# Decayed attention on eight cores: scores computed twice, decay folded into queries and keys

## The chip, the cores and the metric

The kernel runs as one program on the 8 cores of one Trainium2 chip. Cores 0 to 3 are one die and compute the first batch, cores 4 to 7 the other. No core sends data to another. The metric is the device time of the slowest core, in microseconds (us), as the median of several runs.

## What is computed

Two transformer-like layers follow each other on 2 batches of 1024 tokens with 128 channels; only the first layer's attention is touched. It has 16 heads of 8 channels, no mask, and a decay that multiplies the scores before the softmax:

```
q, k, v = (h @ W.T + b).reshape(B, T, 16, 8)      # B, T = 2, 1024
scores  = einsum('bqhd,bkhd->bhqk', q, k) * 8 ** -0.5
decay   = exp(-alpha * abs(query - key))          # alpha = 0.01
out     = softmax(scores * decay) @ v
```

The products of queries and keys have to come out near float32, so each of q and k is split into three bf16 parts whose sum it is, and eight of the nine products of parts are stacked along the contraction: 8 x 8 = 64 rows a head.

## The kernel before

Each core has all 1024 tokens of its batch through the attention (only the second layer cuts tokens among the cores). The stages are blocks with a barrier of all engines between them: layer norm (lines 344 to 500), `head_projections` (q, k, v, their bf16 parts, and the stores of the parts to device memory by SyncE, lines 640 and 641), `decayed_attention`, and then the stages behind it, which the change leaves alone.

`decayed_attention` works through 128 units, each one head with one block of 128 queries against all 1024 keys; the order is group of 4 heads, then 8 query blocks, then the 4 heads of the group. The order on each engine is the order of the code, and only counts of semaphores join the engines. For unit `k`:

- TensorE: `scores(k)` (line 749), two products of 128x128 by 512 columns in bf16 (queries stationary; two heads are stacked on the 128 rows, and the keys of the other head are zeros in `kpad`), written into bank 0 or 1.
- VectorE (line 827): multiplies the 1024 scores by the matching slice of the table `t.decay`, writes them to `t.weighted` and takes their maximum.
- GpSimd (line 730): negates the maximum, one column.
- ScalarE (line 862): exponential of the 1024 values with the negated maximum as bias.
- TensorE: `turn(k)` (line 762), eight 128x128 transposes, keys to the rows, in two halves.
- VectorE `copy_a` (line 811) and ScalarE `copy_b` (line 844): copy a half each, 128x512, out of PSUM to `t.probsT`.
- TensorE: `values` (line 781), for one key block of the pair of query blocks before, four heads on four column groups of 32, 256 columns, in float32 (two instructions a head). A ninth column of ones in `vstat` gives the softmax sums.

ScalarE saves the value sums of a pair from PSUM to `m.raw` (`save`, line 849). TensorE's order in a round is transposes of `k`, scores of `k + 3`, one key block of values. GpSimd copies the values of a group (line 724). At the start, SyncE and GpSimd load the parts back from device memory, replicated over the rows (`load_queries`, line 655; `load_keys`, lines 663 and 665). Ahead of that, in the projection stage, GpSimd fills `kpad` and `vstat` (lines 593 to 595) while VectorE casts and subtracts to make the parts (lines 615 to 621).

## Time and profile before

| | us |
|---|---|
| median of 3 runs (672.12 to 673.33) | 672.95 |
| the profiled execution's own time | 674.51 |
| its span (slowest core, core 7) | 672.7 |
| spans of the eight cores | 666.9 to 672.7 |

Busy shares of the span: TensorE 81%, VectorE 73%, ScalarE 61%, GpSimd 23%. The page shows them in 40 slices of 16.8 us; the attention runs from the end of the third slice into the 19th. A row of a table of groups gives the line, the engine, the operation, output and input with shapes and count, then the busy time and the mean duration, then the engine's idle time ahead of such instructions and what ended it. PE is TensorE, PEld its weight loads, DVE VectorE, ACT ScalarE, POOL GpSimd, SP SyncE; a q behind the name is the engine's queue of instructions that do no arithmetic. Rows of a timeline have start, duration, engine, line, operation and, in brackets, idle time ahead and its releaser. The granted TensorE clock is a share of 2.4 GHz: 1.00 or 0.50.

### The profile page before, as it was taken

The page shows a single profiled execution, that of the slowest core. Times are in us where ns is not written, and L with a number is a line of the kernel's source. Part 1 is how long each engine was busy: PE and PEld are TensorE (multiplying, and loading weights), DVE is VectorE, ACT ScalarE, POOL GpSimd, SP SyncE. Part 2 cuts the span into 40 slices and gives each one's busy share as a digit, 9 for nine tenths or more (in the row PEclk, how much of TensorE's full clock was granted, in tenths as well). Part 3 has the DMA queues.
Part 4 walks back from the last instruction along what each step waited for, and adds up shares of the span by engine and source line. Part 5 has one row for each costly group of instructions (what it writes and reads, how often), then busy time and mean ns, then how long its engine had stood idle before and what let it go on. Part 6 is the DMA issues. An engine that isn't in the chain of part 4 may idle for free. (4 is left out here: it accounts for less than half of the span.)

```text
span 672.7 us, 9323 instructions; the slowest of 8 cores (666.9 to 672.7 us)
## 1 busy us (share of the span) xinstructions
PE 545.5 (81%) x3270; PEld 310.8 (46%) x3270; DVE 488.7 (73%) x966; ACT 411.4 (61%) x607; POOL 152.4 (23%) x219
## 2 busy tenths in 40 slices
PE   2719999999999999997449987996996527776798
PEld 2406565665655656565315654623543111111476
DVE  3738999999999999983645548455666989997432
ACT  3428888888888888884532323405845767775542
POOL 1520101101110110116001117000230147886100
PEclk9958999999999999999658996996995855555599
DMA  8341001000100000000000000000007000000000
GB/s 249 105 113 60 5 2 33 31 1 2 44 21 1 1 2 1 1 2 1 1 0 0 1 0 0 2 0 0 0 1 251 36 0 1 0 0 0 0 1 8
DMA packets 4856, 16.50 MB, mean 25 GB/s; under 512 B 1298, under 2 KB 1426, under 8 KB 4426
## 3 DMA queue, kind: packets, MB, share of 16 engines
q1 hardware_dynamic: 4090, 15.52, 7.1%
q0 software_dynamic: 720, 0.40, 0.3%
q8 instruction: 26, 0.43, 0.3%
q14 instruction: 20, 0.16, 0.1%
HBM read 14.20 MB, written 1.70 MB: 24 GB/s over the span
## 5 line engine op out<-in xcount | busy, mean ns | idle before, releaser
L827 DVE CUSTOM_DVE_ANT_0 attention_arena<-bank,attention_arena 128x1024 f32<-128x1024 f32 x128 | 156.2, 1221 | 26.8 <-PE bank L749 25.0
L862 ACT ACTIVATE attention_arena<-attention_arena,small 128x1024 f32<-128x1024 f32 x128 | 146.5, 1145 | 11.6 <-POOL small L730 10.7
L762 PE MATMUL bank<-ident,attention_arena 128*128 128x128 f32 x1024 | 142.5, 282 | 0.9 <-ACT attention_arena L862 0.9
L762 PEld LDWEIGHTS bank<-ident,attention_arena 128*128 128x128 f32 x1024 | 112.3, 142 | 53.1 <-issue 37.2
L844 ACT ACTIVATE attention_arena<-bank 128x512 f32<-128x512 f32 x128 | 76.3, 596 | 44.1 <-PE bank L762 44.1
L749 PE MATMUL bank<-attention_arena 128*128 128x512 bf16 x256 | 77.9, 387 | 18.3 <-DMA attention_arena<-q_parts 18.3
L811 DVE COPY attention_arena<-bank 128x512 f32<-128x512 f32 x128 | 87.9, 687 | 6.1 <-PE bank L762 6.1
L730 POOL TENSOR_SCALAR small<-small 128x1 f32<-128x1 f32 x128 | 26.6, 208 | 231.5 <-DVE small L827 231.5
L781 PE MATMUL bank<-attention_arena 128*32 128x256 f32 x1024 | 77.2, 389 | 0.6 <-ACT raw L849 0.6
L781 PEld LDWEIGHTS bank<-attention_arena 128*32 128x32 f32 x1024 | 22.8, 108 | 48.2 <-issue 44.8
L2032 POOL TENSOR_TENSOR mixer_arena<-mixer_arena 128x1024 f32<-128x1024 f32 x16 | 37.5, 2346 | 21.1 <-ACT mixer_arena L1975 21.1
L1986 ACT ACTIVATE bank<-mixer_arena 128x1024 f32<-128x1024 f32 x32 | 35.7, 1115 | 8.3 <-DVE mixer_arena L2016 8.3
L1948 PE MATMUL bank<-mixer_arena,ident 128*128 128x512 f32 x32 | 33.2, 1139 | 8.1 <-POOL mixer_arena L2041 8.0
L1939 PE MATMUL bank<-mixer_arena,sel_n 96*128 96x512 bf16 x32 | 16.5, 620 | 24.7 <-DVE mixer_arena L1998 13.6
L749 PEld LDWEIGHTS bank<-attention_arena 128*128 128x128 bf16 x256 | 25.1, 99 | 21.6 <-issue 20.1
L2010 DVE CUSTOM_DVE_ANT_0 mixer_arena<-bank,mixer_arena 128x768 f32<-128x768 f32 x32 | 29.4, 955 | 2.5 <-POOL mixer_arena L2032 0.2
L1566 POOL TENSOR_TENSOR scaled_low<-ffn_tile,scaled_high 128x512 fp32r<-128x512 f32 x8 | 10.3, 1290 | 75.4 <-ACT scaled_high L1627 75.4
L1350 ACT ACTIVATE scaled_n_high<-ffn_tile 128x512 fp32r<-128x512 f32 x16 | 10.1, 632 | 28.2 <-DVE ffn_tile L1322 28.1
L1322 DVE TENSOR_TENSOR ffn_tile<-ffn_n,bank 128x512 f32<-128x512 f32 x16 | 10.9, 688 | 19.3 <-PE bank L1241 19.3
L2209 ACT ACTIVATE ex_tmp<-bank,late 128x256 f32<-128x256 f32 x36 | 15.1, 470 | 14.5 <-PE bank L2165 14.3
L2244 DVE TENSOR_TENSOR ex_tmp<-ex_tmp,bank 128x512 f32<-128x512 f32 x16 | 10.3, 684 | 18.7 <-PE bank L2177 18.2
L1975 ACT ACTIVATE mixer_arena<-bank 128x1024 f32<-128x1024 f32 x16 | 16.4, 1024 | 10.9 <-PE bank L1939 10.8
(345 smaller groups left out, 898.2 us busy)
## 6 DMA issues: line engine op xcount, KB each, us to landing
late<-exp_w SPq DMA_DIRECT2D x1, 4694.5 KB, 16.7
ffn_tile<-ffn_w SPq DMA_DIRECT2D x1, 3072.0 KB, 18.8
attention_arena<-q_parts SPq DMA_DIRECT2D x32, 48.0 KB
attention_arena<-k_parts SPq DMA_DIRECT2D x13, 96.0 KB
att_tile<-att_w SPq DMA_DIRECT2D x1, 1037.0 KB, 8.5
q_parts<-attention_arena SPq DMA_DIRECT2D x3, 256.0 KB, 2.6
k_parts<-attention_arena SPq DMA_DIRECT2D x3, 256.0 KB, 3.5
xC<-x_channels SPq DMA_DIRECT2D x1, 512.0 KB, 6.6
```

Of the source, the lines that this page charges most:

```text
L730: nc.gpsimd.tensor_scalar(negm[:, slot:slot + 1], rowmax[:, slot:slot + 1], -1.0, None, ALU.mult).then_inc(z.negmax, 1)
L749: mm = nc.tensor.matmul(score[u % 2][:, h * SUP:(h + 1) * SUP], t.qpair[:, g % 2, u // 2, i * P:(i + 1) * P], t.kpad[:, g % 2, u, h * SUP: ...
L762: mm = nc.tensor.transpose(bank[:, j * P:(j + 1) * P], t.weighted[:, u, (k0 + j) * P:(k0 + j + 1) * P], m.ident[:, :])
L781: mm = nc.tensor.matmul(pv[32 * h:32 * (h + 1), :], t.vstat[:, g % 2, kb, h, :], t.probsT[:, pair % 2, h, kb, :, :].rearrange("p i q -> p ...
L811: nc.vector.tensor_copy(t.probsT[:, pair % 2, u, 0:KB, i % 2, :], turnA[k % 2].rearrange("p (k q) -> p k q", q=P)).then_inc(z.copiedA, 1)
L827: nc.vector.tensor_tensor_reduce(t.weighted[:, u, :], score[u % 2][:, :], t.decay[:, start:start + T], 1.0, NEG, ALU.mult, ALU.max, rowmax ...
L844: nc.scalar.activation(t.probsT[:, pair % 2, u, KB:QB, i % 2, :], turnB.rearrange("p (k q) -> p k q", q=P), ACT.Copy).then_inc(z.copiedB, 1)
L862: nc.scalar.activation(t.weighted[:, u, :], t.weighted[:, u, :], ACT.Exp, bias=negm[:, slot:slot + 1]).then_inc(z.exped, 1)
L1948: nc.tensor.matmul(y, m.ident[:, :], t.g_read[:, n % 2, :, :].rearrange("p h t -> p (h t)"), start=False, stop=n == DS - 1, skip_group_che ...
L1986: nc.scalar.activation(dA[h][:, :], t.span[:, h, :], ACT.Exp, scale=t.A[:, h * DS + n:h * DS + n + 1]).then_inc(z.decayed, 1)
L2010: nc.vector.tensor_tensor_reduce(g, dA[h][:, 0:LEAD], g, 1.0, 0.0, ALU.mult, ALU.add, t.carry[:, at:at + 1]).then_inc(z.folded, 1)
L2032: nc.gpsimd.tensor_tensor(t.g[:, n % GB, 1, :], t.Bs[:, n % BB, :], t.u[:, 1, :], ALU.mult).then_inc(z.pool_driven, 1)
```

## The change

In softmax(scores * decay) the weights are needed twice in different forms: queries on the rows for the maximum, and keys on the rows for the value products. Before, the second form is the transpose of the first. The change computes the second form anew for the key blocks that don't hold the diagonal, by a second set of score products with keys on the output rows.

- The work is cut into 16 chunks of 8 units (two query blocks by four heads). The decayed scores with queries on the rows are still made for all 1024 keys (VectorE, with the maximum), but only the 256 columns of the chunk's own two key blocks are used further: GpSimd subtracts the maximum from them in place (`lower`), and TensorE transposes them (`turn`), 16 transposes a chunk.
- For the other six key blocks (`across`) the decay exp(-alpha * |i - j|) is a product of a factor of the query and one of the key, and both are folded into copies of q and k (`t.factors`, `t.prod`, made once) that are split into three bf16 parts again: six products of parts, 48 rows, and three rows that carry the negated maximum (`lines`, transposed by `turn_lines`, copied beneath the queries by `put_lines`), times ones in the keys: 51 rows. So the product gives the decayed score less the maximum. Key blocks that are far off need a further power of two, multiplied into the keys by GpSimd (`scale`): 18 of 24 blocks in four chunks. `spread` copies the three rows to the second side's queries in two of four chunks.
- ScalarE takes the exponential straight from PSUM to `t.probsT`, for 128x512 at a time (`exps`), through three PSUM tiles of one bank half each. The copies `copy_a` and `copy_b` are gone. Steps run behind the units by `LAG` = 10, value products by two steps more.
- The plain scores lie on two row halves of 64 (one head's 512 keys each) in place of two stacked heads, and the far products on two row halves too, one pair of heads each. Weights of q, k and their biases are reordered (`t.by_row`) so that two heads' channels lie together.
- VectorE saves the value sums from PSUM (`save`), once a chunk.
- New work ahead: GpSimd prepares the factors beside layer norm and projections (`attention_constants`, `fold_factors`); ScalarE, VectorE and GpSimd make the folded parts at the start of the attention's block, SyncE stores them (6 transfers) and loads them (12 transfers), and does so for each further group of heads (12 loads).

```diff
+def fold_factors(m, pool):
+
+
+    nc, t, step = m.nc, attention_tiles(m), m.pool.on(pool)
+    nc.gpsimd.memset(t.kf_pairs, TWO_ONES)
+    nc.gpsimd.memset(t.vstat[:, :, :, :, :], 0.0)
+    factors = m.raw[:, :, :].rearrange("p n q -> p (n q)")[:, 0:4 * SIDE]
+    step(nc.gpsimd.tensor_scalar(factors, factors, m.r("alpha"), None, ALU.mult))
+    pairs = t.rho[:, 2:8].rearrange("p (c i) -> p c i", i=2)[:, :, 0]
+    for x, s, rho, sign in ((0, 0, pairs, ALU.add), (0, 1, pairs, ALU.subtract),
+                            (1, 0, t.rho[:, 1:7], ALU.subtract), (1, 1, t.rho[:, 2:8], ALU.add)):
+        n = 3 if x == 0 else 6
+        tile = t.factors[:, x, s, :].rearrange("p (c i) -> p c i", c=n)
+        nc.gpsimd.tensor_tensor(tile, tile, rho.unsqueeze(2).broadcast_to([P, n, SIDE // n]), sign)
...
-            nc.gpsimd.memset(t.kpad[:, :, :, :], 0.0)
-            nc.gpsimd.memset(t.vstat[:, :, :, :, :], 0.0)
-            nc.gpsimd.memset(t.vaug[:, :, :, HD:HD + 1], 1.0)
+            fold_factors(m, pool)
...
-                sp.dma_start(m.q_parts[a].rearrange("h d t -> (h d) t"), parts[0][a]).then_inc(m.part_stored[a], 16)
-                sp.dma_start(m.k_parts[:, a], parts[1][a]).then_inc(m.part_stored[a], 16)
-
-
-
-PART_STORED = 16 * 2
-QUERIES, KEYS = 16 * NPART, 16 * 2
-
-
-def load_queries(m, sp, t, g, h, parts=range(NPART)):
+                sp.dma_start(m.q_parts[:, a].rearrange("x d q t -> x (d q) t"), parts[0][a]).then_inc(m.part_stored[a], 16)
+                for s in range(NSUP):
+                    sp.dma_start(m.k_parts[:, s, a].rearrange("x d q t -> x (d q) t"),
+                                 sup(parts[1][a], s)).then_inc(m.part_stored[a], 16)
...
+def key_order(c):
+
+
+    return [2 * c, 2 * c + 1] + list(range(2 * c)) + list(range(2 * c + 2, QB))
+
+
+def far_side(c, j):
+
+
+    return 0 if j < 2 * c else 1
+
+
+def needs_scaling(c, j):
+
+
+    return j < 2 * c - 1 or j > 2 * c + 2
...
+    LAG, AHEAD, BEHIND = 10, 2, 2
...
+            for a, made in enumerate((z.half1, z.half2, z.half3)):
+                for x in range(2):
+                    sp.wait_ge(made, x + 1)
+                    sp.dma_start(m.qk_folded[x, :, a].rearrange("x d q s t -> x (d q) (s t)"),
+                                 t.parts[:, x, a].rearrange("p s t -> p (s t)")).then_inc(m.folded_stored, 16)
+            sp.wait_ge(m.folded_stored, FOLDED_STORED)
+            for e in range(2):
+                load_folded(m, sp, t, 0, e)
...
+            pool.wait_ge(z.constants, POWERS)
+            step(nc.gpsimd.tensor_copy(t.power.rearrange("p s c j -> p (s c j)"), t.far16))
+            for e in range(2):
+                step(nc.gpsimd.memset(t.power[KT * e:KT * e + LINE, :, :, :], 1.0))
+            for x in range(2):
+                pool.wait_ge(z.half2, x + 1)
+                nc.gpsimd.tensor_tensor(t.parts[:, x, 2], t.prod[:, x], t.parts[:, x, 1], ALU.subtract).then_inc(z.half3, 1)
+
+            def lower(k):
+                pool.wait_ge(z.weighted, k + 1)
+                nc.gpsimd.tensor_scalar(own(k), own(k), t.rowmax[:, k % 32:k % 32 + 1], None, ALU.subtract).then_inc(z.lowered, 1)
...
+                maxima = t.negmax.rearrange("p (i e q) -> p e q i", i=2, e=2)
+                rest = t.rest8.rearrange("p (e q i) -> p e q i", e=2, q=2)
+                part = lambda e, a: t.lines[:, c % 2, :, :, KT * e + a]
+                for e in range(2):
+                    ins = nc.gpsimd.tensor_copy(part(e, 0), maxima[:, e])
+                step(ins)
+                for e in range(2):
+                    ins = nc.gpsimd.tensor_tensor(rest[:, e], maxima[:, e], part(e, 0), ALU.subtract)
+                step(ins)
+                for e in range(2):
+                    ins = nc.gpsimd.tensor_copy(part(e, 1), rest[:, e])
+                step(ins)
+                for e in range(2):
+                    ins = nc.gpsimd.tensor_tensor(part(e, 2), rest[:, e], part(e, 1), ALU.subtract)
+                ins.then_inc(z.lines_ready, 1)
...
+                n = scaled_before[b]
+                for e in range(2):
+                    pool.wait_ge(m.folded_loaded[e], FOLDED_LOADED * (g + 1))
+                if n >= SCALED:
+                    user = scaled_before.index(n - SCALED + 1) - 1
+                    pool.wait_ge(z.filled, tile_of(user, 1) + 1)
+                side = far_side(c % 4, j)
+                at = j * P if side == 0 else (j - 2) * P
+                nc.gpsimd.tensor_scalar(t.scaled[:, n % SCALED], t.kf[:, g % 2, :, side, at:at + P],
+                                        t.power[:, side, c % 4, j:j + 1], None, ALU.mult).then_inc(z.keys_scaled, 1)
...
+            for k in range(UNITS + LAG):
+                if k % 32 == 1 and k < UNITS:
+
+                    g = k // 32
+                    after(pool, z.pv_done, QB * 4 * (g - 1))
                     nc.gpsimd.tensor_copy(t.vstat[:, g % 2, :, :, 0:HD + 1],
                                           t.vaug[:, :, g * HG:(g + 1) * HG, :]).then_inc(z.v_ready, 1)
-
-                slot = k % 8
-                pool.wait_ge(z.weighted, k + 1)
-                after(pool, z.exped, k - 7)
-                nc.gpsimd.tensor_scalar(negm[:, slot:slot + 1], rowmax[:, slot:slot + 1], -1.0, None,
-                                        ALU.mult).then_inc(z.negmax, 1)
+                if k < UNITS:
+                    lower(k)
+                    if k % CHUNK == CHUNK - 1:
+                        lines(k // CHUNK)
+                if 0 <= k - LAG + 2 < UNITS:
+                    scale(k - LAG + 2)
+                if k - LAG >= 0 and (k - LAG) % QB == 3:
+                    spread((k - LAG) // QB, k)
...
+            def turn(b, s, c, e):
+
+                after(pe, z.emptied, tile_of(b, e) - 2)
+                tile = tiles[tile_of(b, e) % 3]
+                for q in range(2):
+                    for i in range(2):
+                        k = CHUNK * c + HG * i + 2 * e + q
+                        pe.wait_ge(z.lowered, k + 1)
+                        mm = nc.tensor.transpose(tile[:, (2 * q + i) * P:(2 * q + i + 1) * P],
+                                                 own(k)[:, s * P:(s + 1) * P], m.ident[:, :])
+                mm.then_inc(z.filled, 1)
...
+                after(pe, z.emptied, tile_of(b, 1) - 2)
+                for q in range(2):
+                    for e in range(2):
+                        rows = slice(KT * e, KT * e + FOLDED)
+                        mm = nc.tensor.matmul(tiles[tile_of(b, e) % 3][:, q * 2 * P:(q + 1) * 2 * P], keys[rows, q, :],
+                                              t.qf[rows, g % 2, q, side, at:at + 2 * P], start=True, stop=True)
+                        if q == 1:
+                            mm.then_inc(z.filled, 1)
...
+            for k in range(UNITS + LAG + BEHIND):
+                if 0 <= k - LAG < UNITS:
+                    weights(k - LAG)
+                if k + AHEAD < UNITS:
                     scores(k + AHEAD)
-                if not first:
-                    values(k)
-            for k in range(len(units), len(units) + 2 * HG + 1):
-                values(k)
+                if 0 <= k - LAG - BEHIND:
+                    values(k - LAG - BEHIND)
...
+            def save(c):
+                dve.wait_ge(z.pv_done, QB * (c + 1))
+                nc.vector.tensor_copy(m.raw[:, 2 * c:2 * c + 2, :].rearrange("p n q -> p (n q)"), pv).then_inc(z.raw_saved, 1)
...
+                nc.vector.tensor_tensor_reduce(weighted(k), score[k % 2][:, :], t.decay[:, start:start + T], 1.0, NEG,
+                                               ALU.mult, ALU.max,
+                                               t.rowmax[:, k % 32:k % 32 + 1]).then_inc(z.weighted, 1)
+                if k % QB == (QB - 1 + LAG + BEHIND) % QB and k >= QB - 1 + LAG + BEHIND:
+                    save((k - LAG - BEHIND) // QB)
...
+            def exps(b):
+                c, s = divmod(b, QB)
+                for e in range(2):
+                    after(act, z.pv_done, b + 1 - PROBS)
+                    act.wait_ge(z.filled, tile_of(b, e) + 1)
+                    nc.scalar.activation(t.probsT[:, b % PROBS, e].rearrange("p q t -> p (q t)"),
+                                         tiles[tile_of(b, e) % 3], ACT.Exp).then_inc(z.emptied, 1)
+
+            def put_lines(c):
+
+                act.wait_ge(z.filled, lines_tile(c) + 1)
+                side = 1 if c % 4 == 0 else 0
+                at = (c % 4 - 1 + side) * 2 * P
+                for e in range(2):
+                    rows = slice(KT * e, KT * e + LINE)
+                    ins = nc.scalar.activation(t.qf[rows, (c // 4) % 2, :, side, at:at + 2 * P],
+                                               tiles[lines_tile(c) % 3][rows, :].rearrange("p (q t) -> p q t", q=2), ACT.Copy)
+                ins.then_inc(z.emptied, 1)
...
-                nc.scalar.activation(t.weighted[:, u, :], t.weighted[:, u, :], ACT.Exp,
-                                     bias=negm[:, slot:slot + 1]).then_inc(z.exped, 1)
-                if k:
-                    copy_b(k - 1)
-                pair, at = divmod(k, 2 * HG)
-                if at == SAVED_AT and pair >= 2:
-                    save(pair - 2)
...
+            act.wait_ge(m.folded_stored, FOLDED_STORED)
+            for b in range(UNITS):
+                exps(b)
+                if b % QB == 0:
+                    put_lines(b // QB)
```

## Rows read from the trace of the kernel before

**Rows 1.** Timeline, projection stage to the first scores: start, duration, instruction, idle before.

```profile
18.93 6.92 POOL L593 MEMSET attention_arena<- 128x8192 bf16 x1 [12.99 <-POOLq L477]
...
21.78 4.36 DVE L615 CAST attention_arena<-attention_arena 128x512 bf16<-128x512 f32 x1 [4.37 <-ACT attention_arena L602]
...
25.80 2.09 POOL L594 MEMSET attention_arena<- 128x2048 f32 x1
...
33.81 0.52 SPq L641 DMA_DIRECT2D k_parts<-attention_arena  x1
...
34.87 9.66 SPq L655 DMA_DIRECT2D attention_arena<-q_parts  x12
...
46.49 2.00 PE L749 MATMUL bank<-attention_arena 128*128 128x512 bf16 x4 [16.25 <-DMA attention_arena<-q_parts]
```

**Rows 2.** Timeline, end of the attention, columns as in rows 1.

```profile
302.65 0.29 POOL L546 TENSOR_SCALAR_AFFINE_SELECT causal<-causal 128x128 f32<-128x128 f32 x1 [0.16 <-POOL sel_e L545]
...
309.84 0.38 ACT L849 ACTIVATE raw<-bank 128x256 f32<-128x256 f32 x1 [3.86 <-PE bank L781]
```

**Rows 3.** Busy by stretches: stretch, length, PE, PEld, DVE, ACT, POOL, clock, DMA, GB/s.

```profile
200.00:250.00 50.00, 50.00 (x454) 29.95 (x450) 45.58 (x76) 41.12 (x54) 5.58 (x26) 1.00 0.01 2
```

**Rows 4.** The page's costliest groups: count | busy, mean ns | idle before.

```profile
L827 DVE CUSTOM_DVE_ANT_0 attention_arena<-bank,attention_arena 128x1024 f32<-128x1024 f32 x128 | 156.2, 1221 | 26.8 <-PE bank L749 25.0
...
L862 ACT ACTIVATE attention_arena<-attention_arena,small 128x1024 f32<-128x1024 f32 x128 | 146.5, 1145 | 11.6 <-POOL small L730 10.7
...
L844 ACT ACTIVATE attention_arena<-bank 128x512 f32<-128x512 f32 x128 | 76.3, 596 | 44.1 <-PE bank L762 44.1
...
L811 DVE COPY attention_arena<-bank 128x512 f32<-128x512 f32 x128 | 87.9, 687 | 6.1 <-PE bank L762 6.1
...
L730 POOL TENSOR_SCALAR small<-small 128x1 f32<-128x1 f32 x128 | 26.6, 208 | 231.5 <-DVE small L827 231.5
```

**Rows 5.** Timeline of one unit in the steady loop, columns as in rows 1.

```profile
152.07 0.86 PEld L762 LDWEIGHTS bank<-ident,attention_arena 128*128 128x128 f32 x8 [0.41 <-issue]
...
152.90 0.21 PEld L749 LDWEIGHTS bank<-attention_arena 128*128 128x128 bf16 x2
...
153.21 0.60 ACT L844 ACTIVATE attention_arena<-bank 128x512 f32<-128x512 f32 x1 [0.39 <-PE bank L762]
...
153.53 0.16 PEld L781 LDWEIGHTS bank<-attention_arena 128*32 128x32 f32 x8 [0.42 <-issue]
...
154.10 0.86 PEld L762 LDWEIGHTS bank<-ident,attention_arena 128*128 128x128 f32 x8 [0.41 <-issue]
```

**Rows 6.** Groups by line and shape, engine POOL, columns as in rows 4.

```profile
L2032 POOL TENSOR_TENSOR mixer_arena<-mixer_arena 128x1024 f32<-128x1024 f32 x16 | 37.5, 2346 | 21.1 <-ACT mixer_arena L1975 21.1
...
L2041 POOL TENSOR_TENSOR mixer_arena<-mixer_arena 128x512 f32<-128x512 f32 x16 | 20.3, 1268 | 2.0 <-issue 2.0
...
L2232 POOL TENSOR_SCALAR ex_tmp<-ex_tmp 128x512 f32<-128x512 f32 x2 | 3.0, 1520 | 9.1 <-ACT ex_tmp L2209 9.0
...
L724 POOL COPY attention_arena<-attention_arena 128x288 f32<-128x288 f32 x4 | 1.8, 449 | 0.0
```

**Rows 7.** DMA issues of the whole span: count, KB each, median us to landing.

```profile
k_parts<-attention_arena SPq DMA_DIRECT2D x3, 256.0 KB, 3.5
...
attention_arena<-k_parts POOLq DMA_DIRECT2D x3, 32.0 KB, 7.2
```

**Rows 8.** Busy by stretches, TensorE alone: stretch, length, busy, clock, DMA, GB/s.

```profile
52.00:54.00 2.00, 2.00 (x9) 0.50 0.28 77
...
56.00:58.00 2.00, 2.00 (x16) 1.00 0.18 64
...
315.00:320.00 5.00, 3.52 (x19) 1.00 0.00 0
...
565.00:570.00 5.00, 3.91 (x6) 0.50 0.00 0
```

More of the change, by code:

```diff
@@ L524, in attention_tiles @@
+    t.a128, t.n1, t.r1 = (take(1) for _ in range(3))
+    t.far = take(2 * 4 * 8)
+    t.far16 = take(4 * 8).bitcast(BF16)
+    t.power = take(2 * 4 * 8).rearrange("p (s c j) -> p s c j", s=2, c=4)
+    t.rowmax = take(32)
+    t.negmax, t.rest8 = take(8), take(8)
+    t.bias = take(2)
     assert at <= ar.shape[1], at
     return t
+HELD, PROBS, SCALED = 2 * (HG - 1) * 2 * P + T, 3, 4
 def attention_constants(m, pool):
     nc, t, step = m.nc, attention_tiles(m), m.pool.on(pool)
+    nc.gpsimd.tensor_copy(m.ident16[:, :], m.ident[:, :])
+    nc.gpsimd.memset(t.vaug[:, :, :, HD:HD + 1], 1.0)
+    nc.gpsimd.memset(t.lines[:, :, :, :, :], 0.0)
@@ new lines, in attention_constants, with product_and_sum @@
+    step(nc.gpsimd.tensor_scalar(t.n1, t.a128, 1.0 / LN2, ROUNDER, ALU.mult, ALU.add))
+    step(nc.gpsimd.tensor_scalar(t.n1, t.n1, ROUNDER, None, ALU.subtract))
+    def product_and_sum(out, a, scale, b):
+        step(nc.gpsimd.tensor_scalar(t.term[:, 0:a.shape[1]], a, scale, None, ALU.mult))
+        step(nc.gpsimd.tensor_tensor(out, t.term[:, 0:a.shape[1]], b, ALU.add))
+    product_and_sum(t.r1, t.n1, -LN2_HIGH, t.a128)
+    product_and_sum(t.r1, t.n1, -LN2_LOW, t.r1)
+    step(nc.gpsimd.tensor_scalar(t.steps, t.index, t.r1, None, ALU.mult))
@@ new lines, in turn_lines @@
+            def turn_lines(c):
+                pe.wait_ge(z.lines_ready, c + 1)
+                after(pe, z.emptied, lines_tile(c) - 2)
+                tile = tiles[lines_tile(c) % 3]
+                for q in range(2):
+                    for i in range(2):
+                        mm = nc.tensor.matmul(tile[:, (2 * q + i) * P:(2 * q + i + 1) * P], t.lines[:, c % 2, q, i, :],
+                                              m.ident16[:, :], start=True, stop=True)
+                mm.then_inc(z.filled, 1)
@@ L817, in _ @@
+            for x in range(2):
+                dve.wait_ge(z.half1, x + 1)
+                nc.vector.tensor_tensor(t.prod[:, x], t.prod[:, x], t.parts[:, x, 0], ALU.subtract).then_inc(z.folded, 1)
+            dve.wait_ge(z.constants, GATES)
             gates = m.rowg[:, 0:2 * E]
@@ L835, in _ @@
+                if k % QB == (QB - 1 + LAG + BEHIND) % QB and k >= QB - 1 + LAG + BEHIND:
+                    save((k - LAG - BEHIND) // QB)
+            for c in range((UNITS - LAG - BEHIND) // QB, NCH):
+                save(c)
         @block.scalar
         def _(act):
[L837 to L845 removed]
@@ new lines, in _ @@
+            nc.scalar.preload_act_table(ACT.Exp)
+            for x in range(2):
+                for s in range(2):
+                    nc.scalar.activation(t.factors[:, x, s], t.factors[:, x, s], ACT.Exp, scale=-1.0).then_inc(z.constants, 1)
+            nc.scalar.activation(t.far16, t.far, ACT.Exp, scale=-LN2).then_inc(z.constants, 1)
+            for x in range(2):
+                act.wait_ge(z.folded, x + 1)
+                nc.scalar.activation(t.parts[:, x, 0], t.prod[:, x], ACT.Copy).then_inc(z.half1, 1)
@@ L870, in _ @@
-            save(PAIRS - 2)
-            save(PAIRS - 1)
+            nc.scalar.activation(m.rowg[:, 0:2 * E], m.row[:, at:at + 2 * E], ACT.Exp, scale=-1.0).then_inc(z.constants, 1)
+            for x in range(2):
+                act.wait_ge(z.folded, 2 + x + 1)
+                nc.scalar.activation(t.parts[:, x, 1], t.prod[:, x], ACT.Copy).then_inc(z.half2, 1)
+            act.wait_ge(m.folded_stored, FOLDED_STORED)
+            for b in range(UNITS):
+                exps(b)
+                if b % QB == 0:
+                    put_lines(b // QB)
```

377 lines of the change are left out of this document (239 added, 138 removed).

## The prediction

> **What bounds the kernel now.** I read the busy table by stretches first: one stretch, the decayed attention, is 264 us of the 672.7 us span. The first score product starts at 46.49 us [rows 1], the last value sum is saved at 309.84 us and 0.38 us later the stage is over at 310.2 us [rows 2]. The stretch 200 to 250 us shows TensorE busy throughout, at the full 2.4 GHz (granted clock 1.00) [rows 3]. The costliest groups give the price of one unit (one head, 128 queries, 1024 keys) on the other engines [rows 4]: VectorE 1.22 (decay and maximum) + 0.69 (copy) = 1.91 us, ScalarE 1.15 (exponential) + 0.60 (copy) = 1.74 us, GpSimd 0.21 us. The timeline of one unit shows the period and who sets it [rows 5]: the weight loads of the transposes start at 152.07 and again at 154.10 us, so 2.03 us a unit. Within it TensorE spends 0.83 us on eight transposes, 0.63 us on the two 512-column score products (152.90 to 153.53), 0.57 us on the value products, drains at both switches of shape included. No engine holds TensorE up there, so the loop is TensorE-bound, with VectorE 0.12 us behind. 128 units by 2.03 us = 260 us. I sum against the profiled execution, 674.5 us; the median of the runs is 673.0, so 1.5 us comes off at the end.
>
> **What the change does to TensorE, ScalarE and VectorE.** A step now handles one key block of a chunk (8 units); there are 128 steps. Six of eight steps compute the scores a second time, keys on the output rows, instead of transposing them: four products of 51 rows by 256 columns, lying two by two on different row halves. The scores of line `scores(k)` also lie on two row halves. No row here shows two row halves; the nearest is [rows 5], where the value products of four heads lie on four column groups and eight of 256 columns take 0.57 us. I take the halves as running side by side: 0.32 us for the scores and 0.32 for the far products, with 0.63 each as the upper end (no gain from halves). A far step then costs TensorE 0.32 + 0.32 + 0.57 = 1.21 us. The two transposing steps cost 0.83 + 0.32 + 0.57 = 1.72, one of them 0.3 more for the maxima lines. ScalarE: two exponentials of 128x512 at the 0.60 us of [rows 4], plus two small copies in each chunk (0.15 a unit) = 1.35. VectorE: 1.22 plus one 128x256 save in eight units (about 0.4, from 0.69 for 512 columns) = 1.27. The save that moves to VectorE queues behind the unit's decay product and ahead of the next; only the value sums of the next chunk wait for it, four steps of slack away. A third bound is the handing over of the three PSUM tiles: `across` waits until the first exponential of the step before is done; from there 0.1 (estimate) + 0.32 for the products + 0.28 from last transposing load to ScalarE's start (152.93 to 153.21 [rows 5]) + 0.60 = 1.3 us. A chunk is 6 x 1.33 + 1.72 + 2.0 = 11.7 us, 1.47 us a unit. If the row halves don't overlap it is 1.7.
>
> **GpSimd is what I expect to be late next.** Its 0.21 us a unit becomes three kinds of work, and the price that decides is a one-tensor multiply or subtract of 128x256 (`lower`, one per unit; `scale`, 18 per 32 units). The trace has this form with one column, 0.21 us [rows 4], and with 512 columns, 1.52 us [rows 6]: by the straight line between, 0.86 us for 256. Bounds: below, a copy's price, 0.45 us for 288 columns [rows 6], so 0.42; above, 0.86 + 0.21 = 1.07, if fetching the scalar from a tile costs as much as a small instruction of its own. I take 0.86, since it is the same operation, and the two-tensor form (1.27 us for 512 columns) is also nearer to it than to the copy. Per chunk, `lines` is nine tiny instructions by 0.21 and four waits on itself of about 0.1 (0.16 in [rows 2]): 2.3 us. `spread` is one copy of 512 columns a chunk on average, about 0.65 (0.45 for 288, and 1 ns an element as in the 2048-column memset, 2.09 us [rows 1]). The copy of the values is 0.45 a group. Sum over 32 units: 32 x 0.86 + 18 x 0.86 + 4 x 2.3 + 4 x 0.65 + 0.45 = 55.3 us, 1.73 us a unit. That is above TensorE's 1.47 and below today's 2.03. Beside the attention's VectorE work I charge no contention: GpSimd's 128x1024 products take 2.35 us on average over the mixer's 16 instances, less than twice the 1.27 of half the columns [rows 6], beside VectorE operations that read one operand from PSUM as the decay product does.
>
> The Trainium skill ("GPSIMD Engine Reference", section 4.1 Engine selection) speaks for the low price: one-input work on GpSimd is "roughly line-rate". The 1.52 us row speaks against it; by that rule the time would be that of the second case below.
>
> **The start.** Beside the layer norm GpSimd gets about 7 us of fills, three copies and sixteen tiny dependent steps; I count them at nothing, since GpSimd idles there for 12.99 us before 18.93 [rows 1]; if that cover is gone it is 2 us. In the projection stage GpSimd now has, in place of 6.9 + 2.1 + 0.6 us of fills: two fills 3.1 + 2.1, a scaling of 3072 columns 0.21 + 3071 x 2.57 ns = 8.1, four two-tensor products of 768 columns by 1.8 (between 1.27 for 512 and 2.35 for 1024), 1.3 of small ones: 22 us. VectorE's four casts wait for GpSimd's running instruction: the first took 4.36 us and ended when the long fill did, 26.14 against 25.85 [rows 1]. Each cast adds its 0.4, so GpSimd ends at about 42 us and the casts delay the third parts' stores from 33.8 to about 40. The six stores become nine, 0.5 us more on SP's queue. The first score waits for keys that GpSimd fetches: today a store lands 3.5 us after issue and the second of a pair of key transfers 7.2 us after its own [rows 7]. So it moves by the stores' delay plus one more pair, from 46.5 to 54 us.
>
> Then comes new work. ScalarE makes the factors and halves, VectorE the folded products; GpSimd's two remainders of 1536 columns (0.19 + 1536 x 2.1 ns = 3.4 us each) end at about 61 us, and `lower(0)` sits behind them on its queue. Last stores land at 65.5, the twelve transfers that read them back are issued by 73.5 (0.65 each, between the 0.52 of one store and the 9.66 for twelve loads [rows 1]) and landed by 76. GpSimd waits for them in its own loop at unit 11 (`scale`), with `lower` of all later units queued behind. VectorE and TensorE run ahead to unit 11 only. So the loop is released at 77 us with 116 units of GpSimd's work left.
>
> **The end.** 116 x 0.86 + 15 x 2.3 + 66 x 0.86 + 16 x 0.65 + 1.4 = 203 us: the last lines are ready at 280. Eight steps of TensorE and ScalarE follow, 11.7 us, then 2 us to the last save: 294 us against 310.2. Gain 16 us, 658.3 us profiled, 657 as a median. What follows is unchanged.
>
> **The rivals.**
> *TensorE and ScalarE hold the loop.* If the one-tensor form at 256 columns costs a copy's 0.42, GpSimd needs 1.04 a unit and the chain of PSUM tiles decides: 77 + 126 x 1.47 + 2 = 264, gain 46, 627. For it: the copy row. Against: the 1.52 us row, same operation.
> *GpSimd is dearer (slower than before).* The sum holds 182 instructions of that form after the release and 10 before. At 1.07 us each they add 192 x 0.21 = 40 us: 697. It turns slower above 0.86 + 16.2 / 192 = 0.94 us. For it: neither a scalar from a tile nor bf16 data shows on GpSimd's one-tensor form, and every handover may add to it. Against: the 1- and 512-column rows fix the slope.
> *The clock falls.* Today TensorE is nearly never idle at 2.4 GHz [rows 3]; then it streams perhaps two thirds of the time. In the mixer it is busy 3.91 of 5 us and stays at 1.2 GHz; at 315 us it is busy 3.52 of 5 and keeps 2.4 [rows 8]. It starts the loop at 1.2 GHz. At that level a unit costs 2.3 to 2.75 us, take 2.5: 77 + 315 + 5 = 397, 760. Against: at 1.2 GHz TensorE would be the bound and never idle, and today it was busy all of 52 to 54 us at 1.2 and had 2.4 from 56 us on [rows 8].
> *Row halves run one after the other.* TensorE 1.7 a unit, still under GpSimd's 1.73: no change of the forecast, but it would take 30 us of the first rival's gain.
>
> The Trainium skill ("TensorEngine Tiling (Array Packing)", section Key Properties) says that changing the tiling mode drains TensorE. The drains are in the 0.57 and 0.83 us of [rows 5]; a third switch in two of eight steps would cost by it some 0.15 us each, which GpSimd's 1.73 covers.
>
> **How the numbers follow.** Forecast 657, chance 0.48, its own range 645 to 669 (0.80 to 0.92 us for the form, start 5 us either way). First rival 0.22, second 0.22 (675 to 700), clock 0.06, the rest 0.02. The range, 624 to 698, takes in the first two. Measured differences under 0.2% can't be told from none. Faster: 0.45 of the forecast's, the first rival's 0.22 and 0.01 = 0.68; same: 0.03 from each of forecast and second rival = 0.05; slower 0.27.
>
> **What would show it.** GpSimd busy over 90% between 90 and 270 us, its 128x256 form at 0.86 us, and TensorE's and VectorE's waits ending on it; VectorE's decay product idle before each instance for 0.4 us. Wrong if that form is under 0.7 us (then TensorE or ScalarE wait on each other through the tiles), if the granted clock in the loop is under 0.9, or if the first exponential of a far step starts much before or after 76 us.

## The result and the profile after

| | us |
|---|---|
| before, median of 4 runs (672.12 to 673.44) | 673.14 |
| after, median of 4 runs (723.87 to 726.18) | 725.12 |
| ratio, 95% interval | 1.077 (1.075 to 1.080) |
| span of the profiled execution (slowest core, core 5) | 722.7 |

The change makes the kernel 7.7% slower; the forecast was 657, faster. Now and then an execution is some per cent longer whatever the kernel, the cores of one die then showing a lower granted clock: ratios leave such executions out, and the medians given here are moved by them by at most 0.5 us. The attention ends at 359.9 us where it ended at 310.2 [rows 2], and what follows takes as long as before (722.7 - 359.9 = 362.8 us, before 362.5). So the 50 us arise in the projection stage and the attention.

The timeline of the projection stage and the start (start, duration, instruction, idle time ahead with its releaser), against [rows 1]; L703 is VectorE's subtraction of 512 columns, L701 its cast:

```profile
20.72 1.80 POOL L607 MEMSET attention_arena<- 128x2048 f32 x1
...
22.50 8.21 POOL L609 TENSOR_SCALAR raw<-raw,row 128x3072 f32<-128x3072 f32 x1
22.84 6.70 DVE L703 TENSOR_TENSOR attention_arena<-attention_arena 128x512 f32<-128x512 f32 x1
...
30.80 6.88 POOL L615 TENSOR_TENSOR raw<-raw,attention_arena 128x768 f32<-128x768 f32 x4
31.04 1.83 DVE L703 TENSOR_TENSOR attention_arena<-attention_arena 128x512 f32<-128x512 f32 x1
...
38.00 0.69 DVE L703 TENSOR_TENSOR attention_arena<-attention_arena 128x512 f32<-128x512 f32 x1
...
44.17 1.90 SPq L731 DMA_DIRECT2D k_parts<-attention_arena  x2
...
62.16 1.04 PE L983 MATMUL bank<-attention_arena 64*128 64x512 bf16 x4 [32.71 <-DMA attention_arena<-k_parts]
...
79.14 0.75 SPq L773 DMA_DIRECT2D attention_arena<-qk_folded  x1
...
94.45 0.93 POOL L935 TENSOR_SCALAR attention_arena<-attention_arena 128x256 bf16<-128x256 bf16 x1 [12.16 <-DMA attention_arena<-qk_folded]
```

VectorE's subtraction (L703) starts 0.34 us after GpSimd's scaling (L609), takes 6.70 us beside it and ends at 29.54, 1.2 us before the scaling does by the records of GpSimd, which are rough; beside the two-tensor additions it takes 1.83, and 0.69 once these are over. In the kernel before, GpSimd only had fills there, and the same subtraction took 0.69 us beside the fill that runs from 25.80 to 27.89 [rows 1]:

```profile
26.17 0.69 DVE L617 TENSOR_TENSOR attention_arena<-attention_arena 128x512 f32<-128x512 f32 x1
```

The first score comes at 62.16. GpSimd's loop, which waits for the folded loads, goes on at 94.45; I call this the release.

The steady loop by stretches (stretch, length, busy us of PE, PEld, DVE, ACT, POOL with counts, granted clock, DMA share, GB/s), against [rows 3]:

```profile
150.00:200.00 50.00, 36.85 (x364) 16.05 (x366) 28.45 (x50) 29.46 (x54) 39.39 (x67) 0.90 0.11 34
200.00:250.00 50.00, 38.02 (x380) 16.20 (x372) 29.51 (x52) 29.40 (x54) 40.11 (x68) 0.90 0.19 57
250.00:300.00 50.00, 36.97 (x382) 16.04 (x378) 29.71 (x54) 29.42 (x54) 41.41 (x71) 0.93 0.00 1
```

No engine is busy throughout. TensorE, 50 of 50 us before, has 37 to 38, and GpSimd, which should have had over 45, has 39 to 41. Some of the waits between release and end say who waits for whom (engine, line, waited for: us in all, times, longest):

```profile
DVE raw L1077 <- PE bank L1059: 81.7, 16, 11.3
PEld bank L1034 <- POOL attention_arena L935: 55.5, 39, 3.9
DVE attention_arena L1104 <- PE bank L983: 53.4, 25, 11.3
POOL attention_arena L897 <- DVE attention_arena L1104: 41.8, 15, 5.2
```

VectorE waits 81.7 us in 16 `save`s (L1077) for value products (L1059). The last two of these waits, 11.3 and 8.2 us, stand behind the last decay product and hold up no unit; the 14 inside the loop are 62.1 us, 3.3 to 5.6 each. GpSimd's `lower` (L897) waits 41.8 us for decay products (L1104). The timeline shows how the one makes the other, and ahead of it another stall: TensorE's far products (L1034) wait 3.65 us for the scaled keys (L935), which GpSimd makes only after `lines`:

```profile
208.35 0.13 PEld L1034 LDWEIGHTS bank<-attention_arena 51*128 51x128 bf16 x4 [3.65 <-POOL attention_arena L935]
...
211.37 0.93 POOL L935 TENSOR_SCALAR attention_arena<-attention_arena 128x256 bf16<-128x256 bf16 x1
...
212.17 0.39 PE L983 MATMUL bank<-attention_arena 64*128 64x512 bf16 x2
212.27 0.92 POOL L897 TENSOR_SCALAR attention_arena<-attention_arena 128x256 f32<-128x256 f32 x1
...
213.06 1.09 PE L996 MATMUL bank<-ident,attention_arena 128*128 128x128 f32 x8
213.18 0.92 POOL L935 TENSOR_SCALAR attention_arena<-attention_arena 128x256 bf16<-128x256 bf16 x1
...
214.40 0.64 PE L1059 MATMUL bank<-attention_arena 128*32 128x256 f32 x8
...
215.11 0.42 DVE L1077 COPY raw<-bank 128x256 f32<-128x256 f32 x1 [4.33 <-PE bank L1059]
215.45 1.22 DVE L1104 CUSTOM_DVE_ANT_0 attention_arena<-bank,attention_arena 128x1024 f32<-128x1024 f32 x1
...
216.76 0.93 POOL L897 TENSOR_SCALAR attention_arena<-attention_arena 128x256 f32<-128x256 f32 x1 [2.67 <-DVE attention_arena L1104]
```

The scores that VectorE needs next are in PSUM from 212.6. But `save` is ahead in its queue, and that waits for the chunk's last value products, which TensorE issues a whole transposing round later (214.40). VectorE stands 4.33 us, about 2.6 of them after these scores are there; GpSimd runs dry 2.67 us behind it.

### The profile page after: what moved, and what is told of

The parts are those of the page before. It is cut to its first block and busy times, and to the rows that moved or that the text cites. A ratio compares the mean times of both kernels' runs of the same rounds, so it can differ in the third digit from the quotient of the medians.

```text
span 722.7 us, 9144 instructions; the slowest of 8 cores (713.2 to 722.7 us)
## 1 busy us (share of the span) xinstructions
PE 493.7 (68%) x2952; PEld 243.1 (34%) x2952; DVE 428.1 (59%) x861; ACT 365.3 (51%) x632; POOL 371.0 (51%) x491
## 5 line engine op out<-in xcount | busy, mean ns | idle before, releaser
L1119 ACT ACTIVATE attention_arena<-bank 128x512 f32<-128x512 f32 x256 | 140.3, 595 | 142.4 <-PE bank L1034 94.8
L1104 DVE CUSTOM_DVE_ANT_0 attention_arena<-bank,attention_arena 128x1024 f32<-128x1024 f32 x128 | 150.8, 1221 | 64.7 <-PE bank L983 64.7
L897 POOL TENSOR_SCALAR attention_arena<-attention_arena 128x256 f32<-128x256 f32 x128 | 117.6, 925 | 49.6 <-DVE attention_arena L1104 46.8
L983 PE MATMUL bank<-attention_arena 64*128 64x512 bf16 x256 | 56.1, 435 | 61.3 <-DMA attention_arena<-k_parts 32.7
L1059 PE MATMUL bank<-attention_arena 128*32 128x256 f32 x1024 | 89.0, 423 | 0.2 <-ACT attention_arena L1119 0.2
L1034 PE MATMUL bank<-attention_arena 51*128 51x256 bf16 x384 | 40.6, 291 | 60.6 <-POOL attention_arena L935 36.9
L935 POOL TENSOR_SCALAR attention_arena<-attention_arena 128x256 bf16<-128x256 bf16 x72 | 66.6, 926 | 15.2 <-DMA attention_arena<-qk_folded 12.2
L1077 DVE COPY raw<-bank 128x256 f32<-128x256 f32 x16 | 6.8, 425 | 81.7 <-PE bank L1059 81.7
L1034 PEld LDWEIGHTS bank<-attention_arena 51*128 51x128 bf16 x384 | 12.0, 95 | 104.1 <-POOL attention_arena L935 55.5
L996 PE MATMUL bank<-ident,attention_arena 128*128 128x128 f32 x256 | 44.9, 332 | 0.0
L996 PEld LDWEIGHTS bank<-ident,attention_arena 128*128 128x128 f32 x256 | 36.4, 174 | 19.1 <-ACT attention_arena L1119 15.5
L983 PEld LDWEIGHTS bank<-attention_arena 64*128 64x128 bf16 x256 | 13.4, 99 | 78.9 <-issue 36.3
L1059 PEld LDWEIGHTS bank<-attention_arena 128*32 128x32 f32 x1024 | 21.0, 112 | 38.5 <-issue 24.2
```

What stands on the lines that cost most here:

```text
L897: nc.gpsimd.tensor_scalar(own(k), own(k), t.rowmax[:, k % 32:k % 32 + 1], None, ALU.subtract).then_inc(z.lowered, 1)
L935: nc.gpsimd.tensor_scalar(t.scaled[:, n % SCALED], t.kf[:, g % 2, :, side, at:at + P], t.power[:, side, c % 4, j:j + 1], None, ALU.mult).t ...
L983: mm = nc.tensor.matmul(score[k % 2][:, h * SUP:(h + 1) * SUP], t.q[g % 2][rows, e, u % 2, i * P:(i + 1) * P], t.k[g % 2][rows, e, u % 2, ...
L996: mm = nc.tensor.transpose(tile[:, (2 * q + i) * P:(2 * q + i + 1) * P], own(k)[:, s * P:(s + 1) * P], m.ident[:, :])
L1034: mm = nc.tensor.matmul(tiles[tile_of(b, e) % 3][:, q * 2 * P:(q + 1) * 2 * P], keys[rows, q, :], t.qf[rows, g % 2, q, side, at:at + 2 * P ...
L1059: mm = nc.tensor.matmul(pv[32 * h:32 * (h + 1), :], t.vstat[:, g % 2, j, h, :], t.probsT[:, b % PROBS, h // 2, h % 2, :], start=(s == 0), ...
```

## The experiments

Theory 1: the save, in VectorE's order of work, uses up the two units by which VectorE runs ahead, and GpSimd, the bound, starves behind it. Theory 2: the idle time is GpSimd's own, in the stretch of `lines` and `scale` in which TensorE waits 3.65 us for it (the first line above), and the save is only where VectorE happens to stand. The first edit moves the save to ScalarE:

```diff
-                    save((k - LAG - BEHIND) // QB)            # VectorE, behind unit 8c+19's product
+                if b % QB == BEHIND - 1 and b > QB:            # ScalarE, behind exps(b)
+                    save(b // QB - 1)
```

> The save of a chunk's value sums leaves VectorE and goes to ScalarE, behind the exponentials of step 8c+9; everything else as in the changed kernel. Theory 1 (the save, standing in VectorE's queue until TensorE has issued the chunk's last value products, uses up the two units by which VectorE runs ahead, and GpSimd then starves about 3 us in each of 16 chunks): the chunk falls from 17.4 us to GpSimd's own sum, 8 x 0.925 + 4.5 x 0.926 + 1.9 (lines) + 0.6 (spread) = 14.1 to 14.6 us, some 45 us less in all: about 680 us (670 to 690), GpSimd busy over 90% between 150 and 300 us and its waits for the decay product under 10 us. Theory 2 (the idle time comes from GpSimd's own hump of lines and scaling, 3.6 us in which TensorE stands still, and the save only happens to be where VectorE waits): no more than 5 us less, 720 to 725, the wait moves from the save to the next decay product.

693.3 us, ratio to before 1.030 (1.028 to 1.032): 31.8 us less than the changed kernel. The same stretches:

```profile
200.00:250.00 50.00, 43.19 (x452) 18.37 (x454) 34.79 (x57) 36.12 (x69) 46.35 (x75) 0.92 0.14 43
250.00:300.00 50.00, 40.15 (x408) 17.36 (x407) 31.71 (x55) 32.91 (x62) 46.01 (x83) 0.90 0.01 2
```

GpSimd now has 45 to 46 of 50 us. Between 150 and 300 us its wait for the decay product is 8.0 us, 23.7 in the changed kernel:

```profile
POOL attention_arena L897 <- DVE attention_arena L1100: 8.0, 6, 1.9
```

Theory 2 is out as the account of these 32 us, though the stall that it names is still there: TensorE's far products wait for scaled keys up to 3.5 us. The gain is smaller than the 45 us expected, and the time lies outside the 670 to 690 given. The second edit leaves the save on VectorE, two units later in its queue:

```diff
-                if k % QB == (QB - 1 + LAG + BEHIND) % QB and k >= QB - 1 + LAG + BEHIND:
-                    save((k - LAG - BEHIND) // QB)
+                if k % QB == (QB - 1 + LAG + BEHIND + 2) % QB and k >= QB - 1 + LAG + BEHIND + 2:
+                    save((k - LAG - BEHIND - 2) // QB)
```

> The save stays on VectorE but stands two units later in its queue, by when the chunk's last value products have long been issued. Theory 1: VectorE no longer waits in the save (wait under 10 us in all where it was 82), while TensorE's first value products of the next chunk wait for it instead, some 1 us a chunk, behind scores already issued: 680 to 698 us. Theory 2: 720 to 726 us.

694.96 us, ratio 1.032 (1.030 to 1.035). So it is neither the engine nor the copy's 0.42 us that costs, but the place in the queue: 30 us for two units. Inside the loop VectorE no longer waits in a save; 18.2 us in two waits are left at the end, behind the last decay product. TensorE now waits for the save, as expected, a little at a time (between 150 and 300 us):

```profile
PEld bank L1059 <- DVE raw L1077: 10.5, 10, 1.1
```

The next pair takes GpSimd's price away, with the save on either engine:

```diff
-                nc.gpsimd.tensor_scalar(own(k), own(k), t.rowmax[...], None, ALU.subtract)
+                nc.gpsimd.tensor_scalar(own(k)[:, 0:1], own(k)[:, 0:1], t.rowmax[...], None, ALU.subtract)
-                nc.gpsimd.tensor_scalar(t.scaled[:, n % SCALED], t.kf[..., at:at + P], ..., ALU.mult)
+                nc.gpsimd.tensor_scalar(t.scaled[:, n % SCALED, :, 0:1], t.kf[..., at:at + 1], ..., ALU.mult)
```

> GpSimd's two big operations, the subtraction of the maximum and the scaling of far keys, work on one column instead of 256 (about 0.2 us instead of 0.925), the other columns are left as they are, and the exponentials have scale 0 to keep their results finite; this leaves work out. The save stays in VectorE's queue. Theory 1: the loop is then TensorE's and ScalarE's, 11.7 us a chunk by the forecast's sum, plus most of the 3 us stall at the save, 14 to 15 us: 675 to 690 us, VectorE waiting over 40 us in the save. Theory 2: the save costs nothing once GpSimd is quick: 11.7 to 12.5 us a chunk, 630 to 645 us.

> As the run with GpSimd's operations on one column (the same work is left out), and the save on ScalarE as well. Theory 1: about 40 us less than with the save on VectorE, 630 to 645 us. Theory 2: the same as that run within 5 us.

667.3 us with the save on VectorE (ratio 0.991, 0.988 to 0.994), 642.1 with it on ScalarE (0.955, 0.952 to 0.957). Both leave work out, so they are no kernels to use. The first lies between the two ranges given, the second in the one of theory 1. The save costs 25 us even where GpSimd is quick, less than the 40 expected. With the save still on VectorE, TensorE is busy 42 of 50 us and keeps its full clock:

```profile
200.00:250.00 50.00, 42.30 (x474) 17.71 (x466) 37.08 (x65) 37.07 (x69) 22.52 (x89) 1.00 0.09 30
```

With both gone, TensorE is busy 48 to 49 us of 50 at a clock of 0.98 to 1.00:

```profile
150.00:200.00 50.00, 48.79 (x548) 22.16 (x540) 41.86 (x70) 44.43 (x85) 24.69 (x97) 1.00 0.25 77
```

Which of GpSimd's operations to move, and does VectorE pay for sharing with it? First the subtraction of the maximum, moved to VectorE behind each decay product, then instead the scaling of the far keys, moved to VectorE; both with the save on ScalarE:

```diff
+                dve.wait_ge(z.weighted, k + 1)
+                nc.vector.tensor_scalar(own(k), own(k), t.rowmax[...], None, ALU.subtract).then_inc(z.lowered, 1)
```

> The save on ScalarE, and the subtraction of the maximum on VectorE, right behind each decay product; GpSimd keeps scaling, lines and spread. Theory 1 (after the save, GpSimd's sum of about 14.4 us a chunk is the bound): GpSimd falls to 4.5 x 0.93 + 1.9 + 0.6 = 6.7 us a chunk and VectorE rises from 8 x 1.30 to 8 x about 1.7 = 13.6 us, which is then the bound: 0.8 us a chunk less than with the save alone moved, about 680 us (665 to 688). Rival (VectorE's operations on two places in SBUF wait behind GpSimd's running ones, as the 6.7 us subtraction of the projection stage did): each of the 128 subtractions waits up to 0.9 us, and the time is 700 us or more.

```diff
-                    scale(k - LAG + 2)          # GpSimd
+                scale(k - LAG + 2)              # VectorE, the same lines on nc.vector, behind unit k's product
```

> The save on ScalarE, and the scaling of the far keys (128x256 bf16, 72 instructions) on VectorE, two steps behind the decay product of the same round. Theory 1: GpSimd 8 x 0.93 + 1.9 + 0.6 = 9.9 us a chunk, VectorE 8 x 1.30 + 4.5 x about 0.3 = 11.8, ScalarE 8 x 1.19 + 0.4 + 1.2 = 11.1, TensorE's far steps as in the run with thin operations: 12 to 12.7 us a chunk, 645 to 665 us. Rival (shared access to SBUF): the 72 moved ones cost VectorE up to 1 us each, 15 us a chunk at worst, 690 us.

664.2 us (0.987, 0.984 to 0.989) and 642.5 us (0.955, 0.952 to 0.957). Both are a little faster than the ranges given (665 to 688 and 645 to 665); the second lands where the thin operations did. The rival, VectorE waiting out GpSimd's running instruction each time, is out for both: the moved subtraction took 0.36 us on average, not up to 0.9 more. The moved scaling by shape (count | busy, mean ns | idle before) in the second run:

```profile
L1068 DVE TENSOR_SCALAR attention_arena<-attention_arena 128x256 bf16<-128x256 bf16 x71 | 21.9, 313 | 6.7 <-PE bank L1013 6.7
```

313 ns on VectorE for what takes GpSimd 926; single instances take up to 0.51 us beside the usual 0.28, which may be waits for GpSimd. Over the 71 that is some 2 us, against 51 us gained. The fourth corner of the square is the scaling moved and the save left:

> The scaling of the far keys on VectorE, and the save left in VectorE's queue where the changed kernel has it. With the changed kernel (725.1 us), the save alone moved (693.3) and both moved (642.5) this is the fourth corner of a square. Theory 1 (the save stalls the round of units and GpSimd sits idle behind it, so each edit has a worth of its own): the save costs here what it cost with thin operations on GpSimd, 25 us, or up to 32: 667 to 676 us, with VectorE waiting over 30 us in the save. Rival (with GpSimd 5 us a chunk lighter the stall at the save is made up before the next one): within 8 us of 642.5.

675.0 us (1.002, 1.000 to 1.003), within theory 1's range. The square, us:

| | scaling on GpSimd | scaling on VectorE |
|---|---|---|
| save on VectorE | 725.1 | 675.0 |
| save on ScalarE | 693.3 | 642.5 |

The save is worth 31.8 and 32.5 us, the scaling 50.1 and 50.8: the two add, within the scatter of the runs. The rival (the stall is made up before the next one) is out.

The start. ScalarE takes the multiplication of the exponents by alpha, else as the changed kernel:

```diff
-    step(nc.gpsimd.tensor_scalar(factors, factors, m.r("alpha"), None, ALU.mult))
+            nc.scalar.activation(factors, factors, ACT.Copy, scale=m.r("alpha"))
```

> The changed kernel with one thing different: the multiplication of the 3072 columns of exponents by alpha (8.21 us on GpSimd in the projection stage) is done by ScalarE ahead of its first projection epilogue, about 2.5 us there, while TensorE's first projections run. Theory 1 (GpSimd's long instruction holds VectorE's subtraction for 6.7 us, and with it the third parts, the stores and the first score): the first score comes 5 to 7 us earlier than 62.2, the loop's release as much before 94.4, the whole 717 to 721 us. Rival (the key and folded transfers after it set the release, whatever the stage does): the release stays at 93 to 95 us, and the time at 724 to 726 us.

718.5 us (1.067, 1.064 to 1.069), 6.6 less. Its timeline, to be laid beside the first fence:

```profile
18.52 2.85 ACT L685 ACTIVATE raw<-raw,row 128x3072 f32<-128x3072 f32 x1 [1.94 <-PEq L487]
...
23.22 1.83 DVE L705 TENSOR_TENSOR attention_arena<-attention_arena 128x512 f32<-128x512 f32 x1
...
30.80 0.46 DVE L703 CAST attention_arena<-attention_arena 128x512 bf16<-128x512 f32 x1
...
88.36 0.94 POOL L937 TENSOR_SCALAR attention_arena<-attention_arena 128x256 bf16<-128x256 bf16 x1 [12.07 <-DMA attention_arena<-qk_folded]
```

The subtraction that took 6.70 us takes 1.83, and the release comes at 88.36, 6.1 us earlier. Then this edit on top of the two of the square's best corner:

> Save on ScalarE, scaling of the far keys on VectorE, and the exponents' multiplication by alpha on ScalarE in the projection stage. Theory 1: the start's 6.6 us and the loop's gain add, since the first moves the release of the loop and the second what follows it: 636 us (634 to 638). Rival (the earlier start is lost again in the loop, through the transfers of the next group or the clock): 640 to 643 us.

638.3 us (0.948, 0.946 to 0.950): 4.2 less than without it, the release at 90.64 in place of 94.36. It adds, though less than the 6.6 of the run before, and the time lies between the two ranges given. Last, three attempts on what holds the release after that:

```diff
+            for e in range(2):                      # ahead of the second group's transfers, on SP
+                sp.wait_ge(m.folded_loaded[e], FOLDED_LOADED)
```

> As the run before, and SP issues the second group's queries and keys only when the first group's folded ones have landed. Theory that the two sets of transfers share bandwidth and that this sets the release: the folded ones land 2 to 4 us earlier, 632 to 634 us. Theory that they land as late by themselves (the stores before them and their own many short pieces): within 1 us of the run before.

> As the run before, and the two third parts of the folded queries and keys (128x1536, 3.1 us each on GpSimd) are made on VectorE (about 1.3 to 1.8 us each). If GpSimd's 6.1 us stand on the path to the last folded store, the release comes 3 to 4 us earlier. If that store waits for the earlier ones on SP's queue and in transfer anyway, within 1 us of the run before.

(The wait of the first attempt is kept in this second one.)

> Save on ScalarE, scaling of the far keys on VectorE, the multiplication by alpha on ScalarE, the third parts on VectorE, the second group's transfers not held back; and on SP's queue the six stores of the folded parts go ahead of the first group's second set of queries, which are issued while the stores are under way. If the stores' start (50.4 us, just when SP has issued 12 transfers of queries) sets the release, it comes 2 to 3 us earlier: 634 to 636 us. If the bytes in flight set it (2.3 MB of stores at about 190 GB/s, the queries beside them), the release stays at 90 to 91 us and the time at 637 to 639 us; slower, 640 or more, if units 4 to 11 now wait for their queries.

638.4, 637.1 and 639.0 us: none differs from 638.3 by more than the runs scatter. Holding the next group back leaves the release at 90.70, and third parts that are ready 3 us sooner leave it at 90.50. Putting the stores first does bring the folded loads' issue from 75.25 to 65.46 us, but the wait goes to the queries that were put behind:

```profile
65.46 0.69 SPq L775 DMA_DIRECT2D attention_arena<-qk_folded  x1
...
75.13 1.03 PE L961 MATMUL bank<-attention_arena 64*128 64x512 bf16 x4 [19.18 <-DMA attention_arena<-q_parts]
...
87.33 0.41 DVE L1067 TENSOR_SCALAR attention_arena<-attention_arena 128x256 bf16<-128x256 bf16 x1
...
90.49 0.39 PE L1012 MATMUL bank<-attention_arena 51*128 51x256 bf16 x4
```

VectorE's first scaling comes at 87.33 and no longer waits for the folded loads, which so landed at least 3 us earlier; it waits for the units whose queries came late. The first far products start at 90.49, where they started at 90.65 in the run before. So the order on SP's queue only moves the wait from one set of transfers to the other. That the bytes in flight set the start of the loop was expected to leave the release at 90 to 91, and it didn't; the idea may hold for queries and folded parts together, but no run made the bytes fewer. This stays open.

## Why the prediction was wrong

The sum after the runs: 657 forecast, 17.5 for the start (94.45 less 77, read off the trace), 31.8 for the save (measured by moving it), 182 x 0.065 = 11.8 for GpSimd's price (an estimate from its mean duration), 7 that no run isolates, in all 725.

- **The step that failed**, and the largest error, is the sentence "the save that moves to VectorE queues behind the unit's decay product and ahead of the next; only the value sums of the next chunk wait for it, four steps of slack away". It asked who waits for the save's result, not what the save waits for, nor what stands behind it on VectorE. Its condition is met only by value products that TensorE issues after a transposing round, so the decay products behind it wait, and GpSimd behind these. Two units later in the same queue 30 of the 32 us are gone. None of the rivals was this one.
- **The start**: the release came at 94.45, not 77. The terms for GpSimd held: 8.21 us for the scaling (8.1), 6.88 for four additions (7.2), 4.5 for the fills (5.2). What failed first is the coupling to VectorE. I counted only VectorE's casts as taking turns with GpSimd, 0.4 us each; but each of its subtractions, two inputs in SBUF, waits too. In the trace of before they didn't, as GpSimd only filled. The last key store was issued by 46.1, not 40. The Trainium skill ("SBUF — State Buffer", section Who interferes with whom) says that a VectorE instruction with two SBUF inputs contends with a GpSimd instruction that reads SBUF, not with one that only writes, and that the loser waits for the whole instruction; the trace agrees: 6.70 us behind the scaling, 1.83 beside the additions, 0.69 beside a fill. Taking the 8.2 us scaling away brought the release forward by 6.1 us. On the way to the release, though, most of the 17.5 us is in the transfers. The last remainder was done at 63.9, not 61. The six stores of 384 KB, which I had landed 4.5 us after it, landed at 79.1, 15.2 us after it and 12.8 after SP had issued them. The loads took 6.8 us to issue (8) and landed 8.5 us after their last issue, not 2.5. (In [rows 1] the first score waits for queries, not for the keys that I reasoned with; after the change it is the keys.)
- **GpSimd's price** was 0.925 us for 128x256 in place of 0.86, in both number types. It is a mis-sized term, under the 0.94 where I had put the turn to slower: by the same sum this alone would have given 669. The low price, near that of a copy, which the first rival needed, did not come.
- **GpSimd as the bound** was right once the save was out of the way (45 to 46 of 50 us busy, 693 us), and the first rival's picture, TensorE and ScalarE holding the loop, is what the best kernels show. Its 627 us assumed the release at 77; with 94.4 it would be 644.5, and 642 was measured. With save and scaling both moved, a chunk takes 11.4 us between 150 and 197 us, where the forecast's sum has 11.7: far steps 1.14 to 1.22 us (1.21), the two transposing ones 1.92 and 2.14 (1.72 and 2.0).
- **The row halves** run side by side, as assumed: two score products of 512 columns take 0.39 us, 0.59 before, and four far ones of 256 also 0.39. The rival that they don't was mis-summed: with 0.63 in each place the steps add up to 1.92 us a unit, not 1.7, which is above GpSimd's 1.73 and would have moved the forecast.
- **The clock** was wrong only a little: 0.90 to 0.93 in the loop, where I had taken 1.00. After a stall of 2.5 us at scaled keys it was 0.50 for some 6 us, as in the line below, and for 3 us after the one of 3.2 us at 205; behind TensorE's wait of 1.4 us at the save it stayed at 1.00. How much TensorE idles in all does not tell the clock: with GpSimd's operations thin it was busy 42 of 50 us at 1.00, with only the save moved 40 to 43 at 0.88 to 0.92. Of the forecast's signs, GpSimd over 90% busy and VectorE idle 0.4 us ahead of each product were both absent: VectorE's idle time came in pieces of 3.3 to 5.6 us at each save and up to 3.2 us ahead of a product.

```profile
172.00:177.00 5.00, 5.00 (x32) 2.57 (x30) 1.23 (x2) 3.27 (x6) 3.82 (x5) 0.50 0.01 3
```

## What to carry to other kernels

A copy out of PSUM that waits for the end of another engine's group belongs in the queue at a point where that group was finished long ago, and the price to ask for is not its 0.4 us but that of everything queued behind it. Where an operation moves between engines, list for each both what it waits for and what waits in line behind it; a look-ahead of two units is spent by one wait of one transposing round. With the save on ScalarE, the far keys' scaling on VectorE and the scaling by alpha on ScalarE, the changed algorithm runs in 638 us, 5.2% faster than the kernel before: the idea was good, its division among the engines was not.

## What the runs showed of the hardware

- GpSimd's one-tensor form with a scalar from a tile takes 925 ns for 128x256 in fp32 and 926 in bf16, and 8212 for 3072; with a constant in place of the scalar it took 1520 for 512 [rows 6]. That is 2.3 to 2.6 ns a further column, and the same for both types at 256. VectorE does the bf16 one in 0.28 us as a rule, three times as fast.
- A VectorE subtraction of 128x512 with both inputs in SBUF takes 0.69 us beside a fill, 1.83 beside additions and 6.70 beside a long scaling on GpSimd; the decay product, with one input in PSUM and one in SBUF, stayed at 1221 ns before and after, with GpSimd busy 11% and 80% of the time.
- Storing the folded parts (2.3 MB) and reading them back takes far longer than issuing the transfers. In the run with the three edits of the best corner and the start, the first store is issued at 50.0 us, the first load at 75.3, the last at 81.7, and the loop is released at 90.6: 41 us, in which VectorE gets through twelve units. The transfers move 185 GB/s from 52 to 64 us, and only 51 from 70 to 74, before the last store lands.
